# Chunk 0 of a state-space stage prepared by itself over four PSUM banks, with top-two and inputs moved to the stage before and all row stores in the steps

### What does this kernel compute?

```python
xn = _layernorm(x)
# gated state-space branch: E = 512, N = 16 states, conv of 4 taps
xr = resid * rsqrt(mean(resid ** 2) + eps) * norm_w
skip = xr @ skip_w.T
x = xr @ in_w.T
x = silu(conv_b + sum(shifted(x, k) * conv_w[:, k] for k in range(4)))
delta = softplus((x @ wd1.T) @ wd2.T + wd2_b)
B, C = x @ wB.T, x @ wC.T
# per step t: h = exp(delta * A) * h + (delta * x) * B ;  y = h . C
y = (y + W_D * x) * silu(skip)
out = resid + y @ out_w.T
# mixture of experts beside it: top 2 of 8
gate_logits = xn @ gate_w.T + gate_b
weights, indices = top_k(gate_logits, 2); weights = softmax(weights)
```

### What was edited?

Chunk 0 gets a sequence of its own, `first_chunk`, over four PSUM banks (`rb`, `cb` and one half of each decay buffer): four input projections in a row, convolutions of channel groups 0 and 1 on TensorE with taps, of groups 2 and 3 on VectorE (one multiply and three multiply-adds), SiLU per group on ScalarE, then the joint projection, the delta projections and the skips. Softplus of chunk 0 is split over ScalarE and VectorE. Chunk 1's input projections follow, ahead of the steps. In `layer0` VectorE takes the top 8 values and indices of each chunk's logits, so the logits no longer pass through DRAM; the norm weight is put into the transposed rows by ScalarE's eviction; and chunk 0's rows and the input weights are loaded into shared tiles before the first stage ends, for which some of its tiles (`xt`, `xn`, `gT`, `qT`, `quad`) are views of shared ones. The counts of the plan take bf16 operands. All 64 row stores are done in the steps, one every fourth. `project_in`, `convolve` and `project_skip` are the loops of matmuls of the pieces as before, with the bank and the rows as arguments.

```diff
+            wait_filled(sp_, "XT1", NCH - 2)
+            sp_.wait_ge(xrT_out, 16 * NCH)
+            sp_.dma_start(hh[:, 1], dram["xrT"][0:P, :, :]).then_inc(dram["xr0_in"], 16)
+            sp_.wait_ge(s_hs2, NCH * KD)
+            sp_.dma_start(first[:, at_si:].rearrange("p (k n) -> p k n", k=KD),
+                          dram["w_si"]).then_inc(dram["w_si_in"], 16)
...
-                    inc_drained(act.activation(xr1T[:, k], ps(f"Q{k}")[:], ACT.Copy), f"Q{k}")
+                    inc_drained(act.activation(xr1T[:, k], ps(f"Q{k}")[:], ACT.Copy, scale=norm1[:, k:k + 1]), f"Q{k}")
...
+                wait_drained(dve, "L", c)
+                dve.tensor_copy(seen[:], lg[:, :, 0])
+                for s in range(SUB):
+                    dve.max(top_v[:, s], lg[:, s]).then_inc(s_top, 1)
+                dve.wait_ge(s_top, c * (2 * SUB + 2) + SUB)
+                dve.tensor_copy(seen[:], top_v[:, :, 0])
+                for s in range(SUB):
+                    dve.max_index(top_i[:, s], top_v[:, s], lg[:, s]).then_inc(s_top, 1)
+                dve.wait_ge(s_top, c * (2 * SUB + 2) + 2 * SUB)
+                dve.tensor_copy(m8[:, bass.ds(c * SUB, SUB), :], top_v[:]).then_inc(s_top, 1)
+                dve.tensor_copy(i8[:, bass.ds(c * SUB, SUB), :], top_i[:].bitcast(F32)).then_inc(s_top, 1)
...
-    PRE = 14
+    EVERY = 4
...
+        early = [rb[:], da[0][:, 0], da[1][:, 0], cb[:]]
+        dt_bank = [early[0], early[1], early[3], early[2]]
+        PRE = {g: n + 1 for n, g in enumerate(["IN0", "IN1", "IN2", "IN3", "CV0", "CV1", "BD", "DT0", "DT1", "DT2", "DT3",
+                                               "SK0", "SK1", "SK2", "SK3"])}
...
-            pool.wait_ge(s_d, D_STEPS)
-            for a in range(PRE):
-                spread_rows(a)
+            pool.wait_ge(s_c0, 7)
+            pool.wait_ge(s_sel, 4)
+            pool.wait_ge(s_pad, 1)
+            pool.wait_ge(s_row, 1)
+            pool.wait_ge(s_hi, 1)
+            pool.tensor_tensor(bcr0, brow, bc3[0][DR:DR + 2 * NST], ALU.subtract).then_inc(s_res, 1)
+            pool.wait_ge(s_mid, 2)
+            pool.tensor_tensor(bc3[0][0:2 * NST], bcr0, bc20, ALU.subtract).then_inc(s_low, 1)
+            pool.wait_ge(s_low, 1)
             for u in range(AHEAD):
                 inputs(u)
             for u in range(STEPS):
                 if u + AHEAD < STEPS:
                     inputs(u + AHEAD)
-                if u % 5 == 2 and PRE + u // 5 < NPICK:
-                    spread_rows(PRE + u // 5)
+                if u % EVERY == 1:
+                    if u == 1:
+                        pool.wait_ge(s_d, D_STEPS)
+                    spread_rows(u // EVERY)
...
+            act.wait_ge(s_d, 3)
+            act.activation(ex[:, 1], ex[:, 0], ACT.Exp).then_inc(s_ex, 1)
             act.wait_ge(s_id, 2)
-            for e in range(KE):
+
+            def make_taps(e):
                 for k in range(TAPS):
                     act.activation(taps[:, e * TAPS + k], ident[:], ACT.Copy, scale=conv_w(e, k)).then_inc(s_diag, 1)
+
+            for e in range(HALF):
+                make_taps(e)
+            for e in range(HALF):
+                act.wait_ge(s_pre, PRE[f"IN{e}"])
+                act.activation(region(0, e), early[e], ACT.Copy).then_inc(s_ev, 1)
+            for e in range(HALF, KE):
+                make_taps(e)
             for e in range(KE):
                 act.activation(diag[:, e], ident[:], ACT.Copy, scale=column("W_D", e)).then_inc(s_diag, 1)
+
+            def first_silu(e):
+                if e < HALF:
+                    act.wait_ge(s_pre, PRE[f"CV{e}"])
+                    act.activation(xs[0][:, e], early[e], ACT.Silu, bias=column("conv_b", e)).then_inc(s_xs0, 1)
+                else:
+                    act.wait_ge(s_cv, (1 + TAPS) * (e - HALF + 1))
+                    act.activation(xs[0][:, e], cv[:, e], ACT.Silu).then_inc(s_xs0, 1)
+
+            for e in FIRST_XS:
+                first_silu(e)
+
+            act.wait_ge(s_pre, PRE["BD"])
+            act.activation(dr, early[2][0:DR], ACT.Copy).then_inc(s_ev, 1)
+            act.activation(brow, early[2][DR:DR + 2 * NST], ACT.Copy).then_inc(s_row, 1)
+            act.activation(bc3[0][DR:DR + 2 * NST, :], early[2][DR:DR + 2 * NST], ACT.Copy).then_inc(s_hi, 1)
...
+            def first_decay_exponent(j):
+                for e in range(HALF * j, HALF * (j + 1)):
+                    act.wait_ge(s_pre, PRE[f"DT{e}"])
+                    act.activation(ez[:, e], dt_bank[e], ACT.Abs, bias=column("dt_b", e)).then_inc(s_abs, 1)
+                act.wait_ge(s_abs, HALF * (j + 1))
+                both = ez[:, HALF * j:HALF * (j + 1)]
+                act.activation(both, both, ACT.Exp, scale=-1.0).then_inc(s_ez, 1)
+
+            first_decay_exponent(0)
+            first_decay_exponent(1)
+            for j in range(2):
+                cols = slice(HALF * j, HALF * (j + 1))
+                act.wait_ge(s_wm, 2 * j + 1)
+                act.activation(lw[:, cols], w[:, cols], ACT.Ln).then_inc(s_ln, 1)
+            act.wait_ge(s_res, 1)
+            act.activation(bc20, bcr0, ACT.Copy).then_inc(s_mid, 1)
+            act.wait_ge(s_mid, 1)
+            act.activation(bc3[0][2 * NST:4 * NST, :], bc20, ACT.Copy).then_inc(s_mid, 1)
...
-            for q, n in slots[:8 + NU]:
-                if (q, n) == (-1, 27):
-                    extra(q, n)
-                    for u in range(2):
-                        decay(u)
-                    continue
-                extra(q, n)
-                if (q, n) == (-2, 28):
-                    act.wait_ge(s_d, 2 * NJ + 1)
-                    act.activation(ex[:, 1], ex[:, 0], ACT.Exp).then_inc(s_ex, 1)
+            act.wait_ge(s_rel, KE)
+            for u in range(2):
+                decay(u)
+            for e in range(KE):
+                take_in(1, e)
...
-            dve.wait_ge(lg_in, 16)
-            for j in range(NJ):
-                step(dve.max(m8[:, j], lg[:, j]), False)
+            step(dve.tensor_copy(pick, i8[:, :, 0:TOPK].rearrange("p j k -> p k j")))
+            dve.wait_ge(s_c0, 2)
+            picks = pick.rearrange("p k (j o) -> p (k j) o", o=1).to_broadcast([P, NPICK, NE])
+            step(dve.tensor_tensor(oh, picks, over(io_e, NPICK), ALU.is_equal))
+            step(dve.tensor_tensor(ex[:, 0], m8[:, :, 1], m8[:, :, 0], ALU.subtract))
             dve.wait_ge(s_prep, 1)
             dve.tensor_scalar(A[:], A[:], -1.0, None, ALU.mult).then_inc(s_A, 1)
             dve.wait_ge(vec_in, 16)
-            dve.wait_ge(w_si_in, 16)
-            for k in range(KD):
-                dve.tensor_scalar(w_si[:, k], w_si[:, k], vec[:, V1["norm_w"] + k:V1["norm_w"] + k + 1], None,
-                                  ALU.mult).then_inc(s_prep, 1)
-            dve.wait_ge(s_d, NJ)
-            for j in range(NJ):
-                step(dve.max_index(i8[:, j], m8[:, j], lg[:, j]), False)
-            step(dve.tensor_tensor(ex[:, 0], m8[:, :, 1], m8[:, :, 0], ALU.subtract))
-            step(dve.tensor_copy(pick, i8[:, :, 0:TOPK].rearrange("p j k -> p k j")))
-            dve.wait_ge(s_c0, 6)
-            picks = pick.rearrange("p k (j o) -> p (k j) o", o=1).to_broadcast([P, NPICK, NE])
-            step(dve.tensor_tensor(oh, picks, over(io_e, NPICK), ALU.is_equal))
+            dve.wait_ge(s_pad, 1)
+            for e in range(HALF, KE):
+                at = (1 + TAPS) * (e - HALF)
+                dve.wait_ge(s_pre, PRE[f"IN{e}"])
+                dve.tensor_copy(region(0, e), early[e]).then_inc(s_cv, 1)
+                dve.wait_ge(s_cv, at + 1)
+                dve.tensor_scalar(cv[:, e], xpad[:, e, 0:T], conv_w(e, 0), column("conv_b", e), ALU.mult, ALU.add).then_inc(s_cv, 1)
+                for k in range(1, TAPS):
+                    dve.wait_ge(s_cv, at + k + 1)
+                    dve.scalar_tensor_tensor(out=cv[:, e], in0=xpad[:, e, k:k + T], scalar=conv_w(e, k), in1=cv[:, e],
+                                             op0=ALU.mult, op1=ALU.add).then_inc(s_cv, 1)
+            dve.wait_ge(s_c0, 7)
...
+            def first_relu(e):
+                dve.wait_ge(s_abs, e + 1)
+                dve.tensor_scalar(dl[0][:, e], dt_bank[e], column("dt_b", e), 0.0, ALU.add, ALU.max).then_inc(s_rel, 1)
+
+            def half(j):
+                return slice(HALF * j, HALF * (j + 1))
+
+            def first_rounding(j):
+
+                dve.wait_ge(s_ez, j + 1)
+                dve.tensor_scalar(w[:, half(j)], ez[:, half(j)], 1.0, None, ALU.add).then_inc(s_wm, 1)
+                dve.wait_ge(s_wm, 2 * j + 1)
+                dve.scalar_tensor_tensor(out=ez[:, half(j)], in0=w[:, half(j)], scalar=1.0, in1=ez[:, half(j)],
+                                         op0=ALU.subtract, op1=ALU.subtract).then_inc(s_wm, 1)
+
+            def first_softplus(j):
+                dve.wait_ge(s_ln, j + 1)
                 dve.wait_ge(s_wm, 2 * j + 2)
```

(128 more changed lines are left out.)

135 lines of the change are left out of this document (64 added, 71 removed).

### Where does the old version spend its time?

How to read it: one execution, slowest core, us unless ns; L and a number is a source line. 1 busy time by engine, 2 the same in 40 slices (tenths; PEclk the granted TensorE clock), 3 DMA queues, 4 the chain that set the end, 5 groups by cost and what they waited for, 6 DMA issues and landing times. The chain is left out here.

```text
span 2410.9 us, 38533 instructions
## 1 busy us (share of the span) xinstructions
PE 2085.1 (86%) x12332; PEld 1689.9 (70%) x12332; DVE 1900.5 (79%) x2512; ACT 1443.1 (60%) x2564; POOL 1151.4 (48%) x751
## 2 busy tenths in 40 slices
PE   7999999998668787878888888665899999999995
PEld 5888878887324455555555555454899999999995
DVE  7566666565338999999999999996788888888883
ACT  7434555443256767667767676643677667666762
POOL 1110111010057989797979797972143434434342
PEclk9999999999778898989898989676999999999997
DMA  9010110110232232323232313140666666666763
GB/s 296 27 44 31 38 43 17 43 44 27 81 105 90 79 108 79 110 81 106 81 108 81 118 70 111 69 160 33 238 207 231 205 228 204 222 217 204 239 198 91
DMA packets 109264, 287.31 MB, mean 119 GB/s; under 512 B 20742, under 2 KB 85654, under 8 KB 90294
## 3 DMA queue, kind: packets, MB, share of 16 engines
q1 hardware_dynamic: 94870, 267.45, 31.4%
q0 software_dynamic: 14304, 18.75, 4.4%
HBM read 239.54 MB, written 50.82 MB: 120 GB/s over the span
## 5 line engine op out<-in xcount | busy, mean ns | idle before, releaser
L1386 POOL TENSOR_TENSOR m_work<-m_ux,m_bb 128x1024 f32<-128x1024 f32 x256 | 600.1, 2360 | 71.4 <-DVE m_hh L1695 64.8
L1543 ACT ACTIVATE m_da<-m_dl,m_A 128x512 f32<-128x512 f32 (+1 forms) x512 | 332.0, 681 | 194.4 <-DVE m_hh L1695 193.1
L2136 PE MATMUL e_h<-e_xTh,e_w1h 128*128 128x256 f32 x1248 | 353.8, 283 | 7.4 <-DVE e_xTl L2072 5.4
L2136 PE MATMUL e_h<-e_xTl,e_w1h 128*128 128x256 f32 x1248 | 349.8, 280 | 0.0
L2136 PE MATMUL e_h<-e_xTh,e_w1l 128*128 128x256 f32 x1248 | 349.7, 280 | 0.0
L1705 DVE TENSOR_TENSOR m_work<-m_hh,m_cb 128x1024 f32<-128x1024 f32 x256 | 312.6, 1221 | 38.2 <-PE m_cb L1786 17.4
L1815 PEld LDWEIGHTS m_y<-m_ident,m_work 128*128 128x128 f32 x2048 | 287.2, 161 | 56.5 <-issue 39.6
L1815 PE MATMUL m_y<-m_ident,m_work 128*128 128x128 f32 x2048 | 320.6, 308 | 1.2 <-DVE m_work L1705 1.2
L1695 DVE TENSOR_TENSOR_SCAN m_hh<-m_da,m_carry,m_work 128x1024 f32<-128x1024 f32 x128 | 299.9, 2343 | 6.1 <-ACT m_work L1554 6.1
L1695 DVE TENSOR_TENSOR_SCAN m_hh<-m_da,m_work 128x1024 f32<-128x1024 f32 x128 | 292.1, 2282 | 11.6 <-ACT m_carry L1564 6.2
L2032 ACT ACTIVATE e_sg<-e_h,e_b 128x256 f32<-128x256 f32 x312 | 145.9, 468 | 202.9 <-PE e_h L2136 202.9
(11 more groups left out here) (300 smaller groups left out, 4928.4 us busy)
## 6 DMA issues: line engine op xcount, KB each, us to landing
m_bb<-scratch_bT SPq DMA_DIRECT2D x64, 1024.0 KB, 4.8
m_first<-in_w SPq DMA_DIRECT2D x20, 2048.0 KB, 8.8
e_w<-in_w SPq DMA_DIRECT2D x19, 2048.0 KB, 8.5
m_first<-in_w SPq DMA_DIRECT2D x20, 1024.0 KB, 11.0
e_w<-in_w SPq DMA_DIRECT2D x19, 1024.0 KB, 11.2
scratch_rec<-empty SPq DMA_DIRECT2D x39, 260.0 KB, 8.4
e_xg<-scratch_rec SPq DMA_DIRECT2D x39, 260.0 KB, 2.8
e_b<-in_b SPq DMA_DIRECT2D x39, 128.0 KB, 3.1
```

The costliest lines, as they stand in the source:

```text
L1386: pool.tensor_tensor(bx[:, u % NB], ux[:, cols], slot.to_broadcast([P, HALF, T]), ALU.mult).then_inc(s_bx, 1)
L1543: act.activation(da[u % NA][:, i, i:T], dl[q % 2][:, e, i:T], ACT.Exp, scale=A[:, at:at + 1]).then_inc(s_exp, 1)
L2136: last = mm(hbank[m % HR][:, j], w[i][:, k, cols], x[i][:, k], start=(p == 0 and k == 0 and j == 0), stop=(p == 2 and k == KD - 1 and j == 1),
```

### How long did it take before?

| | |
|---|---|
| median of 3 runs | 2413.18 us (2410.34 to 2415.7) |
| span of the profiled execution | 2410.9 us |
| PE busy | 2085.1 us (86%) |
| DVE busy | 1900.5 us (79%) |
| ACT busy | 1443.1 us (60%) |
| POOL busy | 1151.4 us (48%) |
| 614 to 630 us: PE / DVE / ACT busy | 6.52 / 9.24 / 7.98 us, PEclk 0.50 |
| 630 to 660 us: PE / DVE / ACT busy | 24.23 / 9.73 / 5.76 us, PEclk 0.98 |
| 660 to 700 us: PE / DVE / ACT busy | 27.00 / 5.74 / 25.54 us, PEclk 0.66 |
| 709.4 to 1660.4 us (the steps): PE / DVE / ACT / POOL busy | 754.47 / 900.51 / 620.98 / 791.90 us, PEclk 0.86 |

### What happened to the run time?

The edit saved 1.6% of the run time.

The change took the kernel from 2414.44 to 2373.07 us (medians of 4 runs each), a ratio of 0.9839 with a 95% interval of 0.9817 to 0.986. The forecast was 2373. The profiled execution has a span of 2370.9 us against 2410.9, that is 40.0 us less.

What follows compares the result with a forecast made beforehand. VectorE was taken to pace the steady steps, with chunk 0's one-bank, one-chain preparation and fourteen stores holding back the first scans. The sum was 2413.2 - 43 + 3 = 2373 us, range 2361 to 2385.

Steps and rivals of the forecast that it cites:

- the start: Start of the second stage: TensorE can start near 615, norm scaling and 32 index searches gone, its inputs there.
- VectorE's work: Before the first scan: plan to about 639, then about 15 instructions of 0.7 to 1.2 us plus hand-overs, to 657.
- chunk 1's projections: Before the third scan: four input projections, 15.6 us before, behind the skips, end near 672; third scan near 673.5.
- what the first stage gives back: First stage: top two cost VectorE some 2 us per chunk, mostly in its TensorE waits; 1 to 2 us in all.
- 1 to 2 us exposed by the stores in the steps: Steps: fourteen more GpSimd stores of about 1.25 us, 17 us against 65 us idle; 1 to 2 us exposed at bursts.
- -43 and +3: Whole kernel: third scan 43 us earlier, at 673.5 in place of 716.4; 3 us given back by first stage and stores.
- The way to the other side: Top two bare (18 us), all fourteen stores delaying steps (17), half-clock TensorE in preparation (14): 2419 us; slower 0.02.

### Why the total came out right, and which steps did not

**The main cause.** Ahead of the first scan of the state space there is no other work to hide the preparation of chunk 0 behind, so every microsecond on its chain counts in full, until chunk 1's projections take over. From the start of the second stage the third scan came after 58.3 us in place of 102.4: 44.1 us less, where the forecast had 43. Four parts of the change make it up. Putting each back in the changed kernel moved the third scan later: the fourteen row stores ahead of GpSimd's first input by 12.6 us (2383.6 us, 0.9885 of the time before, where the change has 0.9839), the inputs loaded at the stage's start by 6.5 us (2377.6 us, 0.9867), all convolutions and skips on TensorE ahead of the joint projection by 5.1 us (2375.5 us, 0.9856), and on top of that order a single bank in place of four by another 20.8 us (2394.9 us, 0.9936). That is 45.0 us in sum. With all four put back together the third scan came at 108.0 us, 49.7 later, and the kernel took 2424.3 us, 1.0058 of the time before. So the parts do not simply add up, and what then stays of the change makes the preparation 5.6 us longer than before; that the sum of the single parts lies so near the 44.1 is in part chance. By time the stores and the single bank are clear of the noise, while the intervals of the late inputs and of the order overlap the change's own; their 6.5 and 5.1 us rest on one profile each, and two profiles with the same second stage had the third scan 3.3 us apart.

The largest part is the single bank. With it each product waits for the eviction of the one before, 0.7 to 0.8 us of idle time, and a convolution took 4.48 us from start to start in place of 3.43; among the delta projections, which two engines read, the waits were 1.6 to 2.2 us. The 20.8 us were measured in the old order. What a single bank costs in the new order was not run.

**Right: the start.** The prediction had TensorE start near the stage's beginning, with the scaling and the index searches gone and the inputs there. It started 0.19 us after it (before, 8.75 us). It delivered the delta projections before VectorE was free of the plan of the rows, as the prediction had it.

**Right path, 3 us too short: VectorE's work.** The forecast had the first scan at 657 us with a first stage that ends at 614.0, 43 us after the stage's start; it came after 46.1. The plan ended 26.3 us after the stage's start in place of 25, and the row of work behind it, 15 instructions in 18 us by the forecast, was 18 instructions in 19.8 us. The step that was left out is that VectorE and GpSimd, put side by side, slow each other. Three of VectorE's products and sums with both inputs in SBUF took 2.06, 3.25 and 2.17 us, where the forecast priced them at no more than the 1.22 us of the kernel before. They ran beside GpSimd's own element-wise work (the first beside its rounding of the B and C rows, the other two beside its products for the first steps), and before the change those products did not start until VectorE had done:

```profile
656.85 1.22 DVE L1769 TENSOR_TENSOR m_spare<-m_spare 128x1024 f32<-128x1024 f32 x1
657.07 14.39 POOL L1425 TENSOR_TENSOR m_work<-m_ux,m_bb 128x1024 f32<-128x1024 f32 x5 [2.48 <-issue]
658.10 3.25 DVE L1772 TENSOR_TENSOR m_dl<-m_spare,m_dl 128x1024 f32<-128x1024 f32 x1
...
662.47 2.17 DVE L1777 TENSOR_TENSOR m_ux<-m_dl,m_xs 128x1024 f32<-128x1024 f32 x1
```

Together they are 3.8 us longer. A fourth product, in the plan, took 1.52 us beside GpSimd in place of 0.69. So without this the first scan would have come earlier than forecast, as the rest of the row was shorter than priced. In the kernel with fourteen stores ahead of GpSimd's first input its products started after VectorE had done, and there the last two of the three took 1.22 and 1.21 us: 3.0 of the 3.8 us were gone.

**Wrong in size the other way: chunk 1's projections.** The forecast took their 15.6 us, from the start of the first to the end of the fourth, from the trace before. Now they took 11.6 us (663.0 to 674.6). Of the 4.0 us, 1.8 are that one of the four ran at the length of half clock (3.62 us, the others 1.98) where before it was two, and 2.0 are shorter waits for ScalarE's evictions between them (0.69 us each, where they had been up to 2.37). They started 44.5 us after the stage's start, 2.5 later than forecast, behind VectorE's copies of the skips. The two about cancel, and the third scan after 58.3 us is near where the forecast had it (59.5). That it is so near is in part luck: with the same second stage and a granted clock of 0.81 in place of 0.88 another profile had it after 61.6 us.

**Failed: what the first stage gives back.** The forecast put 1 to 2 us there, for the top two on VectorE. The first stage ended 4.5 us later in the profile, and the top two are not the reason. The offset was there before any top two ran: VectorE's first cast came at 18.79 us in place of 16.14, because a transfer of 1 KB for the norm weight now stood ahead of the two 1 MB weights, whose landings went from 5.4 and 7.9 us to 7.0 and 10.5 us after their issue; ScalarE's work with the first of them began at 9.37 us in place of 7.28. With that transfer last in the queue the cast was back at 16.13 us and the last logits came at 611.0 us against 611.7 before the change, with the top two in all eight chunks. The step that failed is that the prediction priced the moved computation of the first stage and did not price the load that came with it. In five other profiles with that load in third place the cast came at 17.1 to 18.8 us, so the load cost 1.0 to 2.7 us, and the stage ended at 615.0 to 617.2; what the change's own profile has beyond that is spread between executions. With the load last the kernel took 2369.6 us, 0.9826 of the time before, an interval that overlaps the change's, so no gain in time is shown for it.

**Failed: 1 to 2 us exposed by the stores in the steps.** None is seen. From the third scan to the last it took 941.4 us, and 941.5 before. GpSimd idled 66.4 us in the steps waiting for VectorE's scans, and with fourteen stores fewer there the same stretch took 943.2 us. In five profiles with all 64 stores in the steps it took 940.4 to 942.7 us, so less than about 1 us could not be told.

**The sum.** Forecast: -43 and +3, so -40. The profiles: -44.1 + 4.5, and -0.2 each for the steps and the rest, before rounding -40.0. The gain is the mechanism that was forecast. That the total agrees to the microsecond is luck: the two amounts given back were 3 us in the forecast and 4.5 in the trace, the gain was 1 us larger, and the reasons behind the 3 us were wrong in both parts. The way to the other side that the prediction named (the top two bare, all stores exposed, a half-clock TensorE in the preparation, 2419 us) did not come about: from the start of the second stage to the first scan the granted clock was 0.87.

```profile
618.50:664.60 46.10, 34.49 (x68) 13.82 (x70) 38.46 (x65) 28.42 (x50) 13.59 (x19) 0.87 0.25 85
664.60:1620.50 955.90, 753.45 (x3510) 500.23 (x3508) 900.76 (x527) 625.64 (x1083) 804.69 (x388) 0.86 0.27 97
```

These are windows of the changed kernel: length, then busy us of TensorE, its weight load, VectorE, ScalarE and GpSimd, the granted clock, the DMA share and GB/s. In the steps GpSimd has 804.7 us of work against 791.9 before, in a stretch whose pace VectorE sets.

### What carries over to other kernels?

A stretch in which nothing overlaps is worth its own schedule: give each product of the chain another bank, move off it what the next consumer does not need (here the skips), have its inputs there before it begins, and put work of a helper engine that only has to be done some time into the stretch where that engine waits. Before adding a load to a queue that feeds the start of a kernel, price it by what stands behind it, not by its bytes: 1 KB in third place moved the first cast by 1.0 to 2.7 us, and in last place by nothing, though so small a gain was not told from noise in the kernel's time. And where two chains are put side by side that ran one after the other before, their durations before are a lower bound.

### What did the runs show of the hardware?

VectorE's product or sum of two SBUF tiles (128x1024, f32) took 1.22 us alone and 2.06 to 3.25 us where GpSimd's element-wise work was under way when it began. Two that began 0.1 and 0.2 us ahead of GpSimd's kept their 1.22 us. Five of GpSimd's products took 14.39 us there, 2.88 us each in place of 2.36, with a median of 3.20. In the steps VectorE's product with one input in PSUM stayed at 1.22 us beside the same GpSimd work (256 of them, mean 1222 ns). By the Trainium skill, "SBUF — State Buffer", section "Who interferes with whom", a VectorE instruction with two SBUF inputs contends with a GpSimd instruction that reads SBUF, and one with at most one SBUF input outside the two-port modes does not; the trace agrees on both.

The 1 KB transfer (two values per partition) took 3.2 us to land, where 512 KB ahead of it took 3.9, and put back the landings of the two 1 MB transfers behind it from 5.4 and 7.9 us to 7.0 and 10.5 (6.1 to 6.8 and 9.0 to 10.4 in five other profiles). By the Trainium skill, "DMA: Bandwidth & Descriptors", section "Rules for kernel authors", small transfers under 64 KB are mostly overhead; the trace agrees, and shows that the overhead fell on the neighbours in the queue.

TensorE's first projection of the second stage took 3.73 us and its second 1.90, and the first ran at the length of half clock. The first took 3.5 to 3.75 us in every kernel above, whether the engine had idled 2.2 us, 9.0 or (before the change) 11.1. The second took 1.9 to 3.1, and 3.78 before the change. With the same code the granted clock from the start of the second stage to the third scan was 0.88 in one profile and 0.81 in another, and that stretch was 3.3 us longer in the second.
